# Head maxima of 128 tokens: one VectorE reduction over two PSUM banks in place of two over one bank each

### Which function is being tuned?

```python
# attention: 16 heads of width 16
qh = (layernorm(x) @ Wq.T + bq).reshape(B, 1024, 16, 16)
kh = (ctx @ Wk.T + bk).reshape(B, 77, 16, 16)
vh = (ctx @ Wv.T + bv).reshape(B, 77, 16, 16)
scores = einsum('bqhd,bkhd->bhqk', qh, kh) * scale
attn = softmax(scores, axis=-1)            # subtracts each head's row maximum
x = x + tanh(g_xattn) * (einsum('bhqk,bkhd->bqhd', attn, vh).reshape(B, 1024, 256) @ Wo.T + bo)
# experts: top 2 of 8 for each token, on layernorm(x)
probs = softmax(z @ router_w); top_p, top_e = top_k(probs, 2)
x = x + tanh(g_ffn) * sum_k top_p[k] * (gelu(z @ w_in[e_k] + b_in[e_k]) @ w_out[e_k] + b_out[e_k])
```

### What was edited?

One `tensor_reduce` reads the 4 x 77 scores of both banks of `pM` and writes 8 maxima. The semaphores follow: TensorE signals once, after the second matmul, and both matmuls of a tile wait for the whole reduction of the tile before.

```diff
@@ reduce_max(b, h, i), on VectorE
-                for g in range(2):
-                    dve.wait_ge(sm_ps, 2 * n + g + 1)
-                    nc.vector.tensor_reduce(mx[:, i, MROW * h + 4 * g:MROW * h + 4 * g + 4],
-                                            pM[:, g, 0:4 * KV].rearrange("p (h n) -> p h n", n=KV),
-                                            AX_X, ALU.max).then_inc(sm_red, 1)
+                dve.wait_ge(sm_ps, n + 1)
+                nc.vector.tensor_reduce(mx[:, i, MROW * h:MROW * h + HH].rearrange("p (g h) -> p g h", g=2),
+                                        pM[:, :, 0:4 * KV].rearrange("p g (h n) -> p g h n", n=KV),
+                                        AX_X, ALU.max).then_inc(sm_red, 1)
@@ head_scores(b, h, i), on TensorE
+                if n >= 1:
+                    pe.wait_ge(sm_red, n)
                 for g in range(2):
-                    if n >= 1:
-                        pe.wait_ge(sm_red, 2 * n + g - 1)
-                    nc.tensor.matmul(pM[:, g, 0:4 * KV], qT_hi[:, unit(b, h), i * P:(i + 1) * P],
-                                     kb_hi[:, b // 2, h, g * 4 * KV:(g + 1) * 4 * KV],
-                                     start=True, stop=True).then_inc(sm_ps, 1)
+                    last = nc.tensor.matmul(pM[:, g, 0:4 * KV], qT_hi[:, unit(b, h), i * P:(i + 1) * P],
+                                            kb_hi[:, b // 2, h, g * 4 * KV:(g + 1) * 4 * KV],
+                                            start=True, stop=True)
+                last.then_inc(sm_ps, 1)
@@ transpose_max(b)
-                pe.wait_ge(sm_red, 16 * (b + 1))
+                pe.wait_ge(sm_red, 8 * (b + 1))
@@ transpose_first_max()
-                pe.wait_ge(sm_red, 8)
+                pe.wait_ge(sm_red, 4)
```

### Where does the old version spend its time?

How to read it: one execution, slowest core, us unless ns; L and a number is a source line. 1 busy time by engine, 2 the same in 40 slices (tenths; PEclk the granted TensorE clock), 3 DMA queues, 4 the chain that set the end, 5 groups by cost and what they waited for, 6 DMA issues and landing times.

```text
span 299.2 us, 5613 instructions
## 1 busy us (share of the span) xinstructions
PE 253.3 (85%) x1810; PEld 227.2 (76%) x1810; DVE 174.7 (58%) x446; ACT 120.3 (40%) x283; POOL 161.6 (54%) x177
## 2 busy tenths in 40 slices
PE   7698898799987999698978999798999679989600
PEld 5585586788976899597977999698998569879500
DVE  3997967536595555737695553579533227733126
ACT  5246333234052342134105455855665446635300
POOL 8659519800838200640057376677777777777500
PEclk9889999799999999999999999999999999999965
DMA  7900010310215200130013145233433774565276
GB/s 233 312 1 2 20 54 3 96 45 2 70 37 172 73 2 1 35 107 0 0 50 79 51 140 174 71 101 101 105 95 103 238 255 133 169 135 113 72 219 219
DMA packets 21772, 29.10 MB, mean 97 GB/s; under 512 B 2921, under 2 KB 18538, under 8 KB 21746
## 3 DMA queue, kind: packets, MB, share of 16 engines
q1 hardware_dynamic: 15218, 14.59, 15.5%
q0 software_dynamic: 4416, 12.06, 14.3%
q10 hardware_dynamic: 2112, 2.10, 2.1%
HBM read 18.52 MB, written 10.22 MB: 96 GB/s over the span
## 4 chain that ended last, share of the span: by engine, by line
PE 61%; DVE 18%; DMA 7%; POOL 5%; issue 5%; ACT 3%; SPq 0%; DVEq 0%; POOLq 0%; ACTq 0%
PE pV L1028 18%; PE pM L1028 11%; PE pG L1028 10%; PE pS L1028 9%; DVE z_sb L656 5%; DMA xg<-z_dram,src_i 4%; PE pM L1081 4%; PE pS L1319 3%; PE pS L1291 3%; POOL y_dram L457 2%; DVE st L647 2%; DVE x_sb L717 2%; DVE x_sb L961 2%; DVE mx L689 2%; DMA yc<-y_dram 2%
## 5 line engine op out<-in xcount | busy, mean ns | idle before, releaser
L449 POOL DMA_INDIRECT xg<-z_dram,src_i x46 | 45.6, 992 | 34.8 <-DVE dst_i L882 21.3
L457 POOL DMA_INDIRECT y_dram<-y_sb,dst_i x46 | 46.0, 1000 | 22.8 <-ACT y_sb L613 12.7
L512 ACT ACTIVATE prob<-pS 123x512 f32<-123x512 f32 (+1 forms) x40 | 23.9, 598 | 49.4 <-PE pS L1028 49.4
L1028 PE MATMUL pV<-vb,prob 123*128 123x136 f32 (+1 forms) x320 | 41.8, 281 | 2.2 <-DVE c_sb L703 1.3
L1028 PEld LDWEIGHTS pV<-vb,prob 123*128 123x128 f32 (+1 forms) x320 | 40.1, 192 | 3.8 <-ACT prob L512 2.1
L951 DVE TENSOR_TENSOR hT_lo<-pS,hT_hi 128x256 fp32r<-128x256 f32 x46 | 19.4, 422 | 28.7 <-ACT hT_hi L607 28.6
L689 DVE TENSOR_REDUCE mx<-pM 128x4 f32<-128x308 f32 x64 | 27.6, 472 | 14.5 <-PE pM L1081 14.1
L946 DVE TENSOR_TENSOR xT_lo<-pS,xT_hi 128x256 fp32r<-128x256 f32 x46 | 19.5, 423 | 26.9 <-ACT xT_hi L594 26.6
L600 ACT ACTIVATE h_sb<-pM 128x256 f32<-128x256 f32 x46 | 17.7, 386 | 29.4 <-PE pM L1028 29.3
L359 POOL TENSOR_SCALAR veps<-mv 128x4 f32<-128x4 f32 x8 | 1.9, 233 | 51.2 <-DVE mv L650 51.1
L1028 PE MATMUL pM<-win_hi,xT_hi 128*128 x92 | 26.3, 286 | 0.0
(11 more groups left out here) (183 smaller groups left out, 655.4 us busy)
## 6 DMA issues: line engine op xcount, KB each, us to landing
yc<-y_dram SPq DMA_DIRECT2D x16, 256.0 KB, 5.0
x_sb<-in_x SPq DMA_DIRECT2D x4, 512.0 KB, 7.0
stage<-in_w_in SPq DMA_DIRECT2D x8, 256.0 KB, 2.7
stage<-in_w_out SPq DMA_DIRECT2D x8, 256.0 KB, 2.7
z_dram<-z_sb ACTq DMA_DIRECT2D x4, 512.0 KB, 3.1
out<-x_sb SPq DMA_DIRECT2D x8, 256.0 KB
xg<-z_dram,src_i POOLq DMA_INDIRECT x46, 3.2
y_dram<-y_sb,dst_i POOLq DMA_INDIRECT x46, 2.6
```

Of the source, the lines that this page charges most:

```text
L449: pool.indirect_dma_start(out=xg[:, r, :], out_offset=None, in_=z_dram[n], in_offset=bass.IndirectOffsetOnAxis(ap=src_i[:, j:j + 1], axis= ...
L457: pool.indirect_dma_start(out=y_dram[j // NT], out_offset=bass.IndirectOffsetOnAxis(ap=dst_i[:, j:j + 1], axis=0), in_=y_sb[:, r, :], in_o ...
L512: nc.scalar.activation(prob[0:CLEN[k], s * BN:(s + 1) * BN], pS[0:CLEN[k], n % 2, :], ACT.Exp).then_inc(exp_done, 1)
L1028: last = nc.tensor.matmul(out, l, r, start=(n == 0), stop=(n == len(pairs) - 1))
```

### How long did it take before?

| | |
|---|---|
| time, median of 3 runs | 301.37 us (300.92 to 301.62) |
| profiled execution, its own time | 301.39 us |
| its span | 299.2 us |
| mean granted TensorE clock | 0.967 |
| TensorE matmul busy (PE) | 253.3 us, 85% of the span |
| VectorE busy (DVE) | 174.7 us, 58% |
| GpSimd busy (POOL) | 161.6 us, 54% |
| ScalarE busy (ACT) | 120.3 us, 40% |
| chain that ended last | PE 61%, DVE 18%, DMA 7% |
| of it, the maxima (L689) | 2% |

### Did it help?

Change in run time: +0.95%.

The changed kernel takes 303.93 us (median of 34 runs, 301.61 to 305.85) against 301.49 us before (34 runs, 298.98 to 306.09). The ratio is 1.0095, 95% interval 1.0072 to 1.0118: slower by a little under one per cent, or 2.4 us between the medians. The ratio compares fast runs alone (up to 1.5% above the fastest run of the same kernel), which leaves out ten of the 34 runs of before and none of the changed kernel; over all runs the means are 302.1 and 303.9 us, 1.8 us apart. The forecast was 301.8 us.

The account below looks back on a forecast made before the run. The prediction took the attention blocks as bound by TensorE's fixed order of work. With VectorE's saving mostly idle, some 0.3 us at block ends plus two close-tile places made about 0.5 us slower: 301.8 us, range 300.9 to 302.7.

Parts of the forecast that it names:

- The merged reduction takes 0.79 us and saves 0.07 us against two in a row.: Maxima on VectorE: one merged reduction about 0.79 us against 0.86 us for two, saving 2.2 us in all.
- Most of the saving falls into VectorE's idle time.: Most of VectorE's 2.2 us saving was to be hidden, as it waits 14.1 us for these matmuls.
- At the end of a block the maxima come about 0.07 us later, since the reduction starts after the second matmul.: On the chain, end of the first tiles and of three blocks: maxima about 0.07 us later, some 0.3 us together.
- Where two tiles follow closely, the alternation of the banks is lost, at two places, 0.15 us each.: Two close-tile places: banks no longer alternate, two 0.79 us reductions with about 0.4 us between take 0.15 us longer.
- the place named: Close tiles at 29.36 us: four reductions unbroken in 1.83 us before, forecast to take 0.15 us longer with the change.

Follow-up runs that it names:

- second trace of before: The kernel before run once more with no edit, for a second trace of it: 301.53 us in one run, span 299.3 us.

### Why the forecast had the side right and the size wrong

The forecast was 301.8 us, 0.4 us above before, within 300.9 to 302.7, with a chance of 0.37 for slower by over 0.2% and 0.47 for no change within 0.2%: the side was right in the figure, not in the likeliest case. Measured were 303.93 us against 301.49 us, ratio 1.0095.

- *The merged reduction takes 0.79 us and saves 0.07 us against two in a row.* Right: 0.80 us against 0.86.
- *Most of the saving falls into VectorE's idle time.* Right: the maxima cost VectorE 25.5 us in place of 27.6, and its wait for the rough scores rose to 22.4 us, from 14.1 and 17.9 us in two traces of the kernel before.
- *At the end of a block the maxima come about 0.07 us later, since the reduction starts after the second matmul.* Right: between the last exponential of the third block and the first of the fourth the changed kernel lost 0.07 us more (120.56 to 122.51 us against 117.94 to 119.82 us).
- *Where two tiles follow closely, the alternation of the banks is lost, at two places, 0.15 us each.* This is the step that failed. The lost alternation was the right mechanism; the places were miscounted and the price was too small, taken from VectorE alone. At the place named, four reductions in one run, 0.64 us pass between the two merged reductions and not 0.4, so that VectorE reaches its next instruction 2.21 us after the start of the first (32.14 to 34.35 us), against 1.81 us before (29.36 to 31.17 us): 0.40 us more. And in each of the later blocks three tiles stand 1.21 us apart on TensorE, with one set of exact scores between them, which the forecast took as covered. They had been covered, just: with one bank at a time the reductions followed each other 1.12 to 1.31 us apart in the last block. The new loop is 1.44 us, so TensorE stops at the second and at the third tile, 0.10 to 0.25 us each in the steady blocks, some 0.5 us a block with what follows.

At the place named, VectorE's instruction after the four reductions in the profile before:

```profile
31.17 0.17 DVE L769 MEMSET tri<- 128x128 f16 x1
```

and the same place in the changed kernel's:

```profile
32.14 0.79 DVE L688 TENSOR_REDUCE mx<-pM 128x8 f32<-128x616 f32 x1
33.57 0.80 DVE L688 TENSOR_REDUCE mx<-pM 128x8 f32<-128x616 f32 x1 [0.64 <-PE pM L1080]
34.35 0.17 DVE L768 MEMSET tri<- 128x128 f16 x1
```

The main cause of the loss is the coarse hand-over that comes with the merged instruction. With the two reductions kept and only the hand-over made coarse, the kernel took 305.44 us against 301.51 us, ratio 1.013 (1.0082 to 1.0179): no merging is needed for the loss. Its runs had a lower mean clock, 0.955 against 0.963, but that isn't all: on a stretch of two blocks at full clock the changed kernel needs 1.06 us more than before, and the one with the coarse hand-over and two reductions 1.65 us more.

How far this carries: in one trace of each kernel, with much the same low clock in the first 28 us, the changed kernel is 0.11 us behind at the first exponential and 0.91 us at the first of the second block. A wait for the normalised tiles then hides 0.33 us, and it is 1.12 us behind at the third block and 1.67 us at the fourth. It enters the experts 1.7 us late and ends 2.5 us later (spans 301.8 and 299.3 us). So about 1.7 us of the loss is shown; the rest appears among the gathers of the last experts, where the long waits for data differ from trace to trace (3.1 to 6.3 us each on the chain), and where the changed kernel's trace has a clock of 0.59 between 243 and 250 us, after TensorE had waited 3.4 us for a gather, and the other has 1.00. Whether that belongs to the change stays open. Over many runs little beyond the 1.7 us seems to: among runs with a mean granted clock from 0.955 to 0.965 the changed kernel is 2.0 us slower (21 runs against 18), while the two traces had 0.952 and 0.962.

Open too is why the parts don't add up. With the merged reduction in the last three blocks alone the two-block stretch was 1.02 us longer, yet the kernel took 301.03 us, and with it in the first block alone 301.03 us as well, neither clear of no change. For the last three blocks the interval ends at 0.2% slower, 0.6 us, so no more than that of the microsecond that its trace lost reaches the total. The chance place of the low clock can hide a microsecond in one run (see the end), but that it did so over twelve isn't shown.

The Trainium skill, in Perfetto Trace Analysis, section Optimizing Scalar/DVE Operations, says that grouping operations into larger ones can raise throughput if the engine is saturated, and that where VectorE isn't saturated but causes bubbles on other engines, breaking up instructions may let work finish sooner. Only the second bears on this case, as VectorE was busy for 57% of the span with the change. There the one instruction of 0.80 us came with waits of 0.40 to 0.47 us for TensorE's weight loads, which agrees; but breaking it up alone didn't help. Two instructions with the coarse hand-over came with waits of 0.46 and 0.54 us and took 305.44 us; it was the two with a hand-over for each bank that took 301.49 us. The same skill, in PSUM — Partial Sum Buffer, section Summary: rules for kernel authors, has readers of PSUM work on another bank than the running matmul; that is what the two smaller reductions allowed when each bank was handed over by itself, and no run here shows what a shared bank would do.

### What carries over to other kernels?

Before merging two instructions that serve a double buffer, write down the closed loop between producer and consumer (fill, signal, drain, release) and compare it with the work that stands between two turns; here 1.44 us against 1.21 us, where a kernel with a reduction 0.06 us shorter than its two parts lost about two microseconds. Look at every place where turns are close, in the steady blocks too and not only where the profile already shows a wait: a loop that just fits shows hardly any (0.17 us at the close tiles before). Here the instructions saved on an engine that waits gained nothing, while a signal given later and a buffer held longer cost.

### What was not expected of the hardware?

- What a stop costs isn't what any one wait shows. In the changed kernel, at 103.5 us, the weight load had waited 0.47 us and the matmuls stood idle for 0.05 us (103.48 to 103.53), and from the first exact score of one tile to that of the next it took 1.51 us (102.40 to 103.91), where 1.21 us of work stand. The pair of rough scores itself takes 0.55 us in the timeline there, 0.45 us where the kernel before doesn't stop (103.24 us). Its weight load had a lead of 0.01 us on it in the one and 0.23 us in the other; that this is the reason isn't shown by itself.
- Where the low clock falls matters, and not only how much there is. Both the kernel with merged later blocks and the second trace of before had about 7 us at half clock in the first 28 us: from about 10 to 17 us in the one, from about 20 to 27 us in the other. Up to the first exponential both run the same code, yet it came at 26.14 us in the one and at 27.82 us in the other. The two traces of the kernel before differ in this too: their first exponentials are 2.59 us apart (25.23 and 27.82 us), their spans 0.1 us.
- VectorE's cast of 256 elements of one partition took 2.00 us before, beginning at 32.62 us, and 0.28 us in the changed kernel, at 36.59 us. GpSimd's two operations on the bias table ran beside the first from 29.34 to 34.48 us; in the changed kernel they had ended, by 35.67 us. The second trace of before has 0.28 us as well, at 36.28 us, so it isn't the change; that GpSimd is the cause isn't shown.
